# An eight-core macaron block: router weights loaded between the halves of x, softmax sums taken by TensorE, two clears moved to ScalarE

## The chip, the cores and the metric

The kernel runs on the 8 cores of one Trainium2 chip. Each core works by itself from its own inputs and writes its own share of the output; nothing is exchanged between cores. The metric is the time of one execution on the device in microseconds (us), that of the slowest core.

## The reference

Two sequences of 1024 tokens with 128 features go through three residual steps: a feed-forward block with routing, an attention block, and the feed-forward block again.

```python
x = x + 0.5 * ffn(layernorm(x), ...)
x = x + attn(layernorm(x), ...)
x = x + 0.5 * ffn(layernorm(x), ...)

# ffn: weights = x @ router_w + router_b; of the tokens the 127 best by weight are taken
topv, topi = jax.lax.top_k(weights, 128)
sel_mask = weights > topv[:, -1]
sel_idx = sort(topi[:, :127])
hn = rmsnorm(x_sel, ln1)
q, kk = rope(heads(hn @ wq)), rope(heads(hn @ wk)); v = heads(hn @ wv)   # 16 heads of 8
a = softmax(q @ kk.T / sqrt(8) + m_sel)
x1 = x_sel + (a @ v) @ wo
x2 = x1 + gelu(rmsnorm(x1, ln2) @ w1) @ w2                    # 128 -> 512 -> 128
out = zeros.at[sel_idx].set(x2 * w_sel) + x * (1 - sel_mask)

# attn: causal attention over all 1024 tokens, 16 heads of 8, rope, a linear layer behind it
```

The routing, the gathering and the attention among the 127 chosen tokens are in this text called the feed-forward block, or ffn(0) and ffn(1) for its two uses.

## The kernel before

Four cores share one sequence; each computes the whole of it except the last layer, of which it keeps 32 of 128 columns. The 1024 tokens lie as 8 blocks of 128 (partition = token in a block), in two halves of 4 blocks: half 1 is blocks 4 to 7, half 0 blocks 0 to 3. Everything is in plain 32-bit floats but for the long attention. The instruction streams of the five engines are written by hand and meet in semaphores; each engine takes its own stream in order. In the trace SyncE is SP (its DMA issues SPq), TensorE PE (PEld its weight loads), VectorE DVE, ScalarE ACT and GpSimd POOL.

The order of the work: loads; LayerNorm and router weights of all tokens; their ranks by comparing every pair (`compare`, L662); ffn(0) on the chosen 127; LayerNorm and the long attention over 1024 tokens (some 140 us, by a planned order of steps, untouched by the change); then the ranks again and ffn(1).

**Loads** (L371 to L381). SP issues all of them in one queue: x half 1, x half 0, router weight `rw` (512 bytes for each partition, broadcast), router bias `rb` (4 bytes for each partition), then the rope frequencies and positions, the mask, the weights. `loaded_r` counts `rw` and `rb` together.

**Start of VectorE** (L796 to L806). `moments` (L633 to L641) gives mean and variance of the 4 blocks of one half as `bn_stats`, `bn_aggr` and two small operations, and releases `mv_ready`. `products` (L647) gives x minus mean, times `rw`, summed along the row; `router` (L654, L655) multiplies it by 1/sigma and adds `rb`. Before: moments of half 1, moments of half 0, wait for `loaded_r`, then products and router of half 1, products and router of half 0, and `compare` on all 8 blocks. GpSimd makes 1/sigma (`deviations`, L521, L523) after each half's moments, then runs `angles` (L494 to L516: a chain of some 17 small operations on the rope angles, with a sine and cosine by ScalarE in the middle, L926). After these it fills `ones_row`, and clears `vs` (128x512, L552) and `v_set` (128x4096, L553) and sets one column of 32 of `v_set` to 1 (L554). `vs` is the padded V of the chosen tokens, `v_set` that of all tokens; both are filled later, in a part of their columns, by ScalarE (L952, L1013). ScalarE normalises the tokens (L915), loads the sine table, makes sine and cosine, loads the exponential's table (L930) and then waits for `ht_ps`, the transposed chosen tokens.

**ffn, up to the scores.** TensorE counts ranks from `cmp` (`ranks`, with `keep_warm` matmuls on ones between them, which feed nothing), VectorE adds them (`rcol`, L680) and builds 8 one-hot matrices of slots (`slots_t`, L682); TensorE gathers the chosen tokens by 8 products with them; VectorE copies them out (`xs`, L691); TensorE turns them, ScalarE scales them (`ht`, L935), and TensorE makes Q and K.

**ffn, the attention of the chosen** (16 heads in 4 groups q = 0 to 3 of 4 heads). VectorE adds the mask to the scores of a head and takes its maximum (L731); ScalarE takes the exponential and, by `accum_out`, its sum along the row (L956), for which the program has a second instruction, the read of the accumulator. VectorE inverts the sums of a group (`prob_rec`, 128x4, L744). TensorE turns the probabilities (`prob_turned`, L1167), VectorE copies them to SBUF (`turned`, L737; the last group is ScalarE's, L964). TensorE then lays 1/sum out along the queries, by 4 products of the broadcast `prob_rec` with the identity (L1175), and takes 4 products of `vs` with the turned probabilities (L1182). VectorE copies the 1/sum block (128x128) to SBUF (L749) and multiplies the outputs by it (L751, `normalise_chosen`). The order on VectorE is invert 0, turn 0, invert 1, turn 1, normalise 0, invert 2, turn 2, normalise 1, invert 3, normalise 2, normalise 3; on TensorE prob_turned 0, the turning of the slots, prob_turned 1, outputs 0, prob_turned 2, outputs 1, prob_turned 3 and 4, outputs 2, outputs 3. The four normalised groups go through `wo`, a sum with `xs` gives `x1` (L762), and the hidden layer follows.

Of the kernel before, what the change touches and what calls it, by code (L numbers as in the profile page):

```python
# [10 lines left out]
BATCH, T, D, H = 2, 1024, 128, 16  # L11
SHARE = CORES // BATCH
OWN = D // SHARE
HD = D // H
# [158 lines left out]
def build(nc, x_d, masks_d, pos_d, rw_d, rb_d, fqkv_d, fwo_d, fw1_d, fw2_d, ln1_d, ln2_d,  # L173
# [5 lines left out]
    with ctx:  # L179
# [74 lines left out]
        nmx, prob_sum, prob_rec = (sb(n, [128, H]) for n in ("nmx", "prob_sum", "prob_rec"))  # L254
# [71 lines left out]
        prob_rec_ready, o_ps, o_rec_ready, ot_ready = sem("prob_rec_ready"), sem("o_ps"), sem("o_rec_ready"), sem("ot_ready")  # L326
# [41 lines left out]
        def _(sp):  # L368
# [4 lines left out]
            for h in (1, 0):  # L373
                load(loaded_x[h], (half(xa, h), half(x_d, h)))
            load(loaded_r, (rw[:], rw_d.partition_broadcast(128)), (rb[:], rb_d.partition_broadcast(128)))
            load(loaded_p, (invf[:], invf_d.partition_broadcast(128)), (pos_i[:], pos_d))
# [73 lines left out]
        def _(gp):  # L450
# [101 lines left out]
            P.memset(vs[:].rearrange("p h w -> p (h w)"), 0.0).then_inc(vs_clear, 1)  # L552
            step(P.memset(v_set[:].rearrange("p n h w -> p (n h w)"), 0.0))  # L553
            P.memset(v_set[:, :, :, HD].rearrange("p n h -> p (n h)"), 1.0).then_inc(v_set_clear, 1)  # L554
# [66 lines left out]
        def _(ve):  # L621
# [49 lines left out]
            def ffn(f):  # L671
# [68 lines left out]
                def sums_inverted(q):  # L740

                    hs = slice(HG * q, HG * q + HG)
                    ve.wait_ge(exp_ready, 5 * f + (q + 1 if q < 3 else 5))
                    V.reciprocal(prob_rec[:, hs], prob_sum[:, hs]).then_inc(prob_rec_ready, 1)  # L744

                def normalise_chosen(q):

                    ve.wait_ge(o_ps, G * f + q + 1)
                    V.tensor_copy(o_rec[:, q], bank(OUTPUTS[q], 128, 256)).then_inc(o_rec_ready, 1)  # L749
# [3 lines left out]
                for q in range(3):  # L753
                    sums_inverted(q)
                    turned(q)
                    if q:
                        normalise_chosen(q - 1)
                sums_inverted(3)
# [39 lines left out]
            for n in range(2):  # L798
                moments(0, n, xa, 1 - n)
            ve.wait_ge(loaded_r, 16 * 2)  # L800
            for n in range(2):
                products(1 - n, xa)
                router(0, n, 1 - n)
# [106 lines left out]
        def _(ac):  # L910
# [7 lines left out]
            def ffn(f):  # L918
# [12 lines left out]

                ac.wait_ge(ht_ps, f + 1)
# [21 lines left out]
                for h in range(H):  # L954
                    ac.wait_ge(mx_ready, H * f + h + 1)
                    last = A.activation(prob[:, h, 0:KEEP], sc[:, h, 0:KEEP], ACT.Exp, bias=nmx[:, h:h + 1], scale=-1.0,  # L956
                                        accum_out=prob_sum[:, h:h + 1])
# [559 lines left out]
```

## Time and profile before

| | us |
|---|---|
| median of 3 executions | 239.96 |
| lowest and highest of the 3 | 239.89, 240.45 |
| the profiled execution, its own time | 240.51 |
| its span on the slowest core (core 3) | 238.8 |
| spans of the 8 cores | 236.2 to 238.8 |

The profile is that of one execution. A span runs from the first to the last instruction of a core; the execution's own time is 1.7 us above the longest span. On core 3 PE is busy for 90% of the span, DVE for 75%, ACT for 54% and POOL for 29%. Starts are given in us from the span's start. In a timeline a row is start, length, engine, line, operation, output and inputs, shapes, and the count of instructions that are merged in it; in brackets stands how long the engine was idle ahead of it, and what released it.

### The profile page before, as it was taken

How to read it: one execution, taken by the hardware profiler on the slowest of the kernel's cores; microseconds unless marked ns; L12 is line 12 of the kernel's file. 1: busy time of each engine (PE TensorE's matmuls, PEld its weight loads, DVE VectorE, ACT ScalarE, POOL GpSimd, SP SyncE). 2: the span in 40 equal slices, each digit the busy share in tenths (PEclk: the TensorE clock that was granted, in tenths of full speed). 3: DMA queues.
4: the chain of work that ended last, by engine and by line, in shares of the span. 5: the costliest groups of instructions: out<-in, count | busy, mean ns of one | idle time of the engine just before them, and what ended most of it. 6: DMA issues, size and time to landing. Idle time of an engine off the chain costs nothing.

```text
span 238.8 us, 5000 instructions; the slowest of 8 cores (236.2 to 238.8 us)
## 1 busy us (share of the span) xinstructions
PE 215.8 (90%) x1781; PEld 117.7 (49%) x1781; DVE 178.4 (75%) x599; ACT 128.3 (54%) x303; POOL 68.6 (29%) x135
## 2 busy tenths in 40 slices
PE   6576999898885999999999999999999999789995
PEld 2336967653342433424354344345445655377672
DVE  6898587464875899999979969878840188886943
ACT  3630278304450035817957858767879953205931
POOL 4884290022563104130023023014115451005000
PEclk9996799999997799999999999999999999999999
DMA  3992000000257432303101001000000000000000
GB/s 99 244 308 63 0 3 3 0 0 0 69 154 207 121 100 59 110 0 109 45 5 49 0 5 51 3 0 5 2 6 0 3 1 3 0 0 3 1 3 22
DMA packets 6774, 11.08 MB, mean 46 GB/s; under 512 B 2172, under 2 KB 4572, under 8 KB 6493
## 3 DMA queue, kind: packets, MB, share of 16 engines
q1 hardware_dynamic: 6749, 10.76, 15.1%
q8 instruction: 14, 0.23, 0.4%
q14 instruction: 11, 0.09, 0.1%
HBM read 8.86 MB, written 1.70 MB: 44 GB/s over the span
## 4 chain that ended last, share of the span: by engine, by line
PE 64%; DVE 16%; ACT 7%; DMA 4%; issue 4%; SPq 3%; POOL 2%; DVEq 0%
PE psum L1079 44%; PE psum L1395 14%; DVE parts_cmp L662 4%; ACT shared L956 4%; DVE hidden L868 3%; DMA rb<-in_rb 2%; DVE slots_t L682 2%; DMA k<-qk_parts 2%; PE psum L1167 1%; PE psum L1409 1%; DVE scr L647 1%; SPq L418 1%; POOL rstd L521 1%; SPq L397 1%; PE psum L1175 1%
## 5 line engine op out<-in xcount | busy, mean ns | idle before, releaser
L868 DVE CUSTOM_DVE_ANT_0 hidden<-psum,diagmask 128x128 bf16<-128x128 f32 (+7 forms) x128 | 89.0, 754 | 13.5 <-PE psum L1079 7.3
L1039 ACT ACTIVATE shared<-psum 128x512 f32<-128x512 f32 x108 | 56.8, 607 | 12.0 <-PE psum L1079 11.5
L1079 PE MATMUL psum<-k,q 72*128 72x512 bf16 (+1 forms) x192 | 51.6, 341 | 4.3 <-DMA k<-qk_parts 3.4
L1079 PE MATMUL psum<-q,k 75*128 75x512 bf16 (+2 forms) x192 | 46.7, 327 | 0.3 <-DVE rope_c L881 0.3
L1079 PE MATMUL psum<-ones 128*128 128x512 bf16 x121 | 36.3, 412 | 2.1 <-DVE ones L796 2.1
L1079 PEld LDWEIGHTS psum<-k,q 72*128 72x128 bf16 x192 | 15.6, 100 | 28.9 <-DVE mx L868 16.6
L1395 PE MATMUL psum<-shared,v 128*32 128x256 f32 (+1 forms) x480 | 28.6, 362 | 0.2 <-ACT rope_c L1056 0.2
L1079 PEld LDWEIGHTS psum<-q,k 75*128 75x128 bf16 x192 | 16.7, 97 | 19.8 <-ACT shared L1039 5.3
L593 POOL TENSOR_SCALAR_AFFINE_SELECT shared<-shared 128x512 f32<-128x512 f32 x24 | 14.9, 634 | 31.2 <-ACT shared L1039 30.2
L1039 ACT ACTIVATE parts_cmp<-psum 128x512 f32<-128x512 f32 x36 | 19.2, 602 | 2.8 <-PE psum L1079 2.6
L1395 PEld LDWEIGHTS psum<-shared,v 128*32 128x32 f32 x480 | 13.0, 109 | 11.7 <-issue 4.6
L1079 PEld LDWEIGHTS psum<-ones 128*128 128x128 bf16 x121 | 11.9, 105 | 12.6 <-issue 4.3
L604 POOL CAST max_of<-mx 128x16 bf16<-128x16 f32 x8 | 1.6, 196 | 48.4 <-DVE mx L868 41.5
L1050 ACT ACTIVATE shift<-psum 48x128 bf16<-48x128 f32 x8 | 2.1, 267 | 23.1 <-PE psum L1079 23.1
L662 DVE SCALAR_TENSOR_TENSOR parts_cmp<-psum,xn,later 128x512 bf16<-128x512 f32 (+7 forms) x16 | 12.0, 813 | 0.7 <-PE psum L1093 0.7
L956 ACT ACTIVATE shared<-shared,nmx 128x127 f32<-128x127 f32 x32 | 12.3, 386 | 0.1
L528 POOL TENSOR_TENSOR rs<-ms,neghalf 128x1 f32<-128x1 f32 x4 | 2.3, 564 | 32.0 <-DVE ms L668 32.0
L915 ACT ACTIVATE xn<-xa,nmr,rstd 128x128 f32<-128x128 f32 x16 | 6.5, 482 | 8.3 <-POOL nmr L523 8.3
L521 POOL TENSOR_TENSOR rstd<-veps,neghalf 128x4 f32<-128x4 f32 x6 | 6.2, 1038 | 16.2 <-DVE veps L641 16.2
L868 DVE DVE_READ_ACCUMULATOR2_ANT mx<- 128x1 f32 x128 | 10.7, 83 | 0.0
L1395 PE MATMUL psum<-parts_cmp,v 128*32 128x256 f32 (+1 forms) x160 | 10.3, 362 | 0.0
L1079 PE MATMUL psum<-xn,slots_t 128*128 128x141 f32 x32 | 6.3, 371 | 4.0 <-DVE slots_t L682 4.0
(202 smaller groups left out, 324.5 us busy)
## 6 DMA issues: line engine op xcount, KB each, us to landing
q<-qk_parts SPq DMA_DIRECT2D x24, 96.0 KB
k<-qk_parts SPq DMA_DIRECT2D x24, 96.0 KB
qk_parts<-parts_cmp SPq DMA_DIRECT2D x12, 128.0 KB, 2.4
masks<-in_masks SPq DMA_DIRECT2D x1, 1024.0 KB, 9.1
rope_c<-in_rope SPq DMA_DIRECT2D x1, 1024.0 KB
xa<-in_x SPq DMA_DIRECT2D x2, 256.0 KB, 3.0
fw<-in_fw SPq DMA_DIRECT2D x2, 256.0 KB, 6.4
fwo<-in_fwo SPq DMA_DIRECT2D x1, 256.0 KB, 5.5
```

Source lines behind the costliest of these rows:

```text
L397: sp.dma_start(q_set[HD * PARTS * a:HD * PARTS * (a + 1), g, h].rearrange("p j t -> p (j t)"), src.unsqueeze(1).to_broadcast([HD, PARTS, H ...
L418: sp.dma_start(qk_scr[which, h, :, :, p].rearrange("g d j t -> (g d) j t"), parts[:, which, p, cols]).then_inc(stored_parts[which][h][p], 16)
L521: P.tensor_tensor(half(rstd, h), half(veps, h), neghalf[:, 0:HB], ALU.pow).then_inc(rstd_ready, 1)
L593: last = P.affine_select(out=v, in_=v, compare_op=ALU.is_ge, fill=0.0, base=0, pattern=[[0, HG], [1, 128]], channel_multiplier=-1)
L662: V.scalar_tensor_tensor(cmp[:, CMP_AT[k]:CMP_AT[k + 1]], wrow[:, 128 * k:T], xn[:, k, AUX_W:AUX_W + 1], later[:, 0:T - 128 * k], ALU.is_l ...
L682: V.tensor_scalar(slots_t[:, k], iota_row[:], rcol[:, k:k + 1], None, ALU.is_equal).then_inc(slots_t_ready, 1)
L868: V.tensor_tensor_reduce(out=junk_v[:, x % 3, 0:n], in0=psum[:, first_bank:first_bank + (n + 511) // 512].rearrange("p a c -> p (a c)")[:, ...
L915: last = A.activation(xn[:, k, 0:D], x[:, k], ACT.Identity, bias=nmr[:, k:k + 1], scale=rstd[:, k:k + 1])
L956: last = A.activation(prob[:, h, 0:KEEP], sc[:, h, 0:KEEP], ACT.Exp, bias=nmx[:, h:h + 1], scale=-1.0, accum_out=prob_sum[:, h:h + 1])
L1039: A.activation(p_buf[e % CHUNKS_KEPT][:, n * m:n * m + n, 0:512 // n], bank(BANK_OF["st", e, m][0]).rearrange("p (j q) -> p j q", j=n), AC ...
L1079: return M.matmul(out, w, m, start=start, stop=stop)
L1395: last = M.matmul(psum[VW * j:VW * j + VW, OUTPUT_BANK, q:q + hi - lo], v_set[:, kb, HG * g + j], p_buf[e % CHUNKS_KEPT][:, j, lo:hi], sta ...
```

## The change

Three edits. The load of `rw` and `rb` is issued between the halves of x, and VectorE waits for it right after the moments of half 1: products of half 1, moments of half 0, router of half 1, products and router of half 0. The clears of `vs` and `v_set` and the setting of its ones are taken from GpSimd and given to ScalarE behind `early_exp`, as activations that read `ones_set` (bf16). In both ffn the exponentials have no `accum_out`; the sums come from TensorE, by 4 products of ones with the turned probabilities in place of those with `prob_rec`, behind the wait for the turned probabilities; the four small inversions go, and the copy of the 128x128 block becomes its reciprocal. Declarations that fall away with `prob_sum` and `prob_rec` are left out here.

```diff
@@ -370,9 +370,9 @@
                 for dst, src in pairs:
                     sp.dma_start(dst, src).then_inc(done, 16)
 
-            for h in (1, 0):
-                load(loaded_x[h], (half(xa, h), half(x_d, h)))
+            load(loaded_x[1], (half(xa, 1), half(x_d, 1)))
             load(loaded_r, (rw[:], rw_d.partition_broadcast(128)), (rb[:], rb_d.partition_broadcast(128)))
+            load(loaded_x[0], (half(xa, 0), half(x_d, 0)))
             load(loaded_p, (invf[:], invf_d.partition_broadcast(128)), (pos_i[:], pos_d))
             load(loaded_m, (masks[:], masks_d))
             load(loaded_f, (ln1[:], ln1_d), (ln2[:], ln2_d), (fqkv[:], fqkv_d), (fwo[:], fwo_d), (fw1[:], fw1_d), (fw2[:], fw2_d))
@@ -549,9 +549,6 @@
             angles()
             P.memset(ones_row[:], 1.0)
 
-            P.memset(vs[:].rearrange("p h w -> p (h w)"), 0.0).then_inc(vs_clear, 1)
-            step(P.memset(v_set[:].rearrange("p n h w -> p (n h w)"), 0.0))
-            P.memset(v_set[:, :, :, HD].rearrange("p n h -> p (n h)"), 1.0).then_inc(v_set_clear, 1)
             ffn(0)
             for h in range(2):
                 deviations(2 + h, h)
@@ -737,25 +734,17 @@
                     V.tensor_copy(pt[0:KEEP, HG * q:HG * q + HG],
                                   psum[0:KEEP, TURNED[q]].rearrange("p (h k) -> p h k", k=128)).then_inc(pt_ready_v, 1)
 
-                def sums_inverted(q):
-
-                    hs = slice(HG * q, HG * q + HG)
-                    ve.wait_ge(exp_ready, 5 * f + (q + 1 if q < 3 else 5))
-                    V.reciprocal(prob_rec[:, hs], prob_sum[:, hs]).then_inc(prob_rec_ready, 1)
-
                 def normalise_chosen(q):
 
                     ve.wait_ge(o_ps, G * f + q + 1)
-                    V.tensor_copy(o_rec[:, q], bank(OUTPUTS[q], 128, 256)).then_inc(o_rec_ready, 1)
+                    V.reciprocal(o_rec[:, q], bank(OUTPUTS[q], 128, 256)).then_inc(o_rec_ready, 1)
                     ve.wait_ge(o_rec_ready, G * f + q + 1)
                     V.tensor_tensor(ot[:, q], bank(OUTPUTS[q], 0, 128), o_rec[:, q], ALU.mult).then_inc(ot_ready, 1)
 
                 for q in range(3):
-                    sums_inverted(q)
                     turned(q)
                     if q:
                         normalise_chosen(q - 1)
-                sums_inverted(3)
                 normalise_chosen(2)
                 normalise_chosen(3)
                 ve.wait_ge(x1_ps, f + 1)
@@ -795,12 +784,13 @@
 
             V.memset(ones_set[:], 1.0).then_inc(ones_set_ready, 1)
             V.memset(later[:], 1.0).then_inc(later_set, 1)
-            for n in range(2):
-                moments(0, n, xa, 1 - n)
+            moments(0, 0, xa, 1)
             ve.wait_ge(loaded_r, 16 * 2)
-            for n in range(2):
-                products(1 - n, xa)
-                router(0, n, 1 - n)
+            products(1, xa)
+            moments(0, 1, xa, 0)
+            router(0, 0, 1)
+            products(0, xa)
+            router(0, 1, 0)
             ve.wait_ge(consts_ready, 1)
             for n in range(2):
                 compare(0, n)
@@ -929,6 +919,13 @@
                     ac.wait_ge(trig_ready, 2)
                     A.activation(early_exp[:], red2[:, 0, 0:1], ACT.Exp)
 
+                    A.activation(vs[:].rearrange("p h w -> p (h w)"), ones_set[:, 0:H * VW], ACT.Copy, scale=0.0).then_inc(vs_clear, 1)
+                    for k in range(0, NB, 2):
+                        A.activation(v_set[:, k:k + 2].rearrange("p n h w -> p (n h w)"), ones_set[:], ACT.Copy,
+                                     scale=0.0).then_inc(v_set_clear, 1)
+                    ac.wait_ge(v_set_clear, NB // 2)
+                    A.activation(v_set[:, :, :, HD].rearrange("p n h -> p (n h)"), ones_set[:, 0:NB * H], ACT.Copy).then_inc(v_set_clear, 1)
+
                 ac.wait_ge(ht_ps, f + 1)
                 if f == 0:
                     ac.wait_ge(loaded_f, 16 * 6)
@@ -953,8 +950,7 @@
                              scale=rs[:, 0:1]).then_inc(vs_ready, 1)
                 for h in range(H):
                     ac.wait_ge(mx_ready, H * f + h + 1)
-                    last = A.activation(prob[:, h, 0:KEEP], sc[:, h, 0:KEEP], ACT.Exp, bias=nmx[:, h:h + 1], scale=-1.0,
-                                        accum_out=prob_sum[:, h:h + 1])
+                    last = A.activation(prob[:, h, 0:KEEP], sc[:, h, 0:KEEP], ACT.Exp, bias=nmx[:, h:h + 1], scale=-1.0)
                     if h % HG == HG - 1 or h == H - HG // 2 - 1:
                         last.then_inc(exp_ready, 1)
 
@@ -1009,7 +1005,7 @@
 
             def values(h):
                 ac.wait_ge(v_ps, h + 1)
-                ac.wait_ge(v_set_clear, 1)
+                ac.wait_ge(v_set_clear, NB // 2 + 1)
                 A.activation(half(v_set, h)[:, :, :, 0:HD].rearrange("p n h w -> p (n h) w"),
                              bank(h).rearrange("p (x w) -> p x w", w=HD), ACT.Copy).then_inc(v_ready, 1)
 
@@ -1169,15 +1165,13 @@
 
                 def outputs(q):
 
-                    pe.wait_ge(prob_rec_ready, G * f + q + 1)
-                    for j in range(HG):
-                        h = HG * q + j
-                        M.matmul(psum[VW * j:VW * j + VW, OUTPUTS[q], 128:256], prob_rec[:, h:h + 1].to_broadcast([128, VW]), ident[:],
-                                 start=True, stop=True)
                     if q < 3:
                         pe.wait_ge(pt_ready_v, 3 * f + q + 1)
                     else:
                         pe.wait_ge(pt_ready_a, 2 * (f + 1))
+                    for j in range(HG):
+                        M.matmul(psum[VW * j:VW * j + VW, OUTPUTS[q], 128:256], ones_row[0:KEEP, 0:VW], pt[0:KEEP, HG * q + j],
+                                 start=True, stop=True)
                     for j in range(HG):
                         last = M.matmul(psum[VW * j:VW * j + VW, OUTPUTS[q], 0:128], vs[0:KEEP, HG * q + j], pt[0:KEEP, HG * q + j],
                                         start=True, stop=True)
```

## Rows read from the trace of the kernel before

**Rows 1.** Span and mean granted clock of one of the eight cores.
```profile
core 5: 238.4 us, clock 0.968
```

**Rows 2.** Core 3, pieces of the chain that ended last: start, length, what.
```profile
2.22 5.17 DMA rb<-in_rb
...
10.53 6.00 DVE parts_cmp L662 x16
...
17.16 2.96 DVE slots_t L682
```

**Rows 3.** Core 3, timeline, the moments of the two halves.
```profile
3.54 0.87 DVE L633 BATCH_NORM_STATS2 stats<-xa 128x6 f32<-128x128 f32 x4 [0.46 <-DMA xa<-in_x]
...
5.01 0.87 DVE L633 BATCH_NORM_STATS2 stats<-xa 128x6 f32<-128x128 f32 x4
```

**Rows 4.** DMA issues: size of each, us from issue to landing.
```profile
xa<-in_x SPq DMA_DIRECT2D x2, 256.0 KB, 3.0
```

**Rows 5.** Core 3, timeline of 9 to 26 us: POOL and ACT around the clears.
```profile
9.02 0.37 POOL L523 TENSOR_TENSOR nmr<-nmean,rstd 128x4 f32<-128x4 f32 x1
...
16.43 0.20 ACT L930 ACTIVATE early_exp<-red 128x1 f32<-128x1 f32 x1
...
16.53 3.51 POOL L553 MEMSET v<- 128x4096 f32 x1
...
25.83 0.37 ACT L935 ACTIVATE ht<-psum,ln 128x128 f32<-128x128 f32 x1 [9.20 <-PE psum L1191]
```

**Rows 6.** Core 3, timeline, the slots and `ht` of ffn(1).
```profile
209.29 1.66 DVE L682 TENSOR_SCALAR slots_t<-iota_row,rcol 128x128 f32<-128x128 f32 x8
...
213.01 0.37 ACT L935 ACTIVATE ht<-psum,ln 128x128 f32<-128x128 f32 x1 [7.81 <-PE psum L1191]
```

**Rows 7.** Core 3, windows: busy of PE, PEld, DVE, ACT, POOL, granted clock, DMA share, GB/s.
```profile
20.00:21.00 1.00, 0.83 (x3) 0.83 (x4) 1.00 (x7) 0.00 (x0) 0.39 (x2) 0.50 0.19 51
```

**Rows 8.** Core 6, timeline: the slots and `ht`.
```profile
19.99 1.67 DVE L682 TENSOR_SCALAR slots_t<-iota_row,rcol 128x128 f32<-128x128 f32 x8
...
23.72 0.37 ACT L935 ACTIVATE ht<-psum,ln 128x128 f32<-128x128 f32 x1 [7.07 <-PE psum L1191]
```

**Rows 9.** ACT groups, shapes apart: busy us, mean ns, idle before.
```profile
L956 ACT ACTIVATE shared<-shared,nmx 128x127 f32<-128x127 f32 x32 | 12.3, 386 | 0.1
...
L983 ACT ACTIVATE diagmask<-ones 128x1024 bf16<-128x1024 bf16 x1 | 1.1, 1056 | 0.0
```

**Rows 10.** Core 3, timeline, the attention of the chosen in ffn(0), ACT and DVE.
```profile
29.06 1.27 ACT L943 ACTIVATE shared<-kt,headmask 128x128 f32<-128x128 f32 x4
...
37.49 0.29 DVE L749 COPY shared<-psum 128x128 f32<-128x128 f32 x1
...
38.42 0.69 DVE L737 COPY shared<-psum 127x512 f32<-127x512 f32 x1 [0.23 <-PE psum L1167]
...
40.34 0.29 DVE L749 COPY shared<-psum 128x128 f32<-128x128 f32 x1 [0.61 <-PE psum L1182]
...
40.87 0.28 DVE L749 COPY shared<-psum 128x128 f32<-128x128 f32 x1
...
41.19 0.29 DVE L751 TENSOR_TENSOR umask<-psum,shared 128x128 f32<-128x128 f32 x1
```

**Rows 11.** DVE groups, shapes apart: the two reciprocals.
```profile
L879 DVE RECIPROCAL zrec<-psum 128x16 f32<-128x16 f32 x8 | 2.0, 254 | 8.9 <-PE psum L1409 8.7
...
L744 DVE RECIPROCAL prob_rec<-prob_sum 128x4 f32<-128x4 f32 x8 | 1.3, 168 | 0.0
```

**Rows 12.** Core 5, timeline: the products, the slots and `ht`.
```profile
8.48 0.35 DVE L647 SCALAR_TENSOR_TENSOR scr<-xa,mv,rw 128x128 f32<-128x128 f32 x1 [1.34 <-DMA rb<-in_rb]
...
18.94 3.20 DVE L682 TENSOR_SCALAR slots_t<-iota_row,rcol 128x128 f32<-128x128 f32 x8
...
25.61 0.37 ACT L935 ACTIVATE ht<-psum,ln 128x128 f32<-128x128 f32 x1 [8.21 <-PE psum L1191]
```

**Rows 13.** Core 6, windows, a stretch of the ranks.
```profile
10.70:17.50 6.80, 5.73 (x33) 3.02 (x35) 6.69 (x23) 3.57 (x7) 5.38 (x17) 0.50 0.72 195
```

More of the change, by code:

```diff
@@ L253, in build @@
         ms, rs = (sb(n, [128, 2]) for n in ("ms", "rs"))
-        nmx, prob_sum, prob_rec = (sb(n, [128, H]) for n in ("nmx", "prob_sum", "prob_rec"))
+        nmx = sb("nmx", [128, H])
         umask = sb("umask", [128, MB, 128])
@@ L325, in build @@
         pt_ps, pt_ready_v, pt_ready_a = sem("pt_ps"), sem("pt_ready_v"), sem("pt_ready_a")
-        prob_rec_ready, o_ps, o_rec_ready, ot_ready = sem("prob_rec_ready"), sem("o_ps"), sem("o_rec_ready"), sem("ot_ready")
+        o_ps, o_rec_ready, ot_ready = sem("o_ps"), sem("o_rec_ready"), sem("ot_ready")
         x1_ps, x1_ready, x1t_ps, x1t_ready, rs_row_ps, hid_ps = sem("x1_ps"), sem("x1_ready"), sem("x1t_ps"), sem("x1t_ready"), sem("rs_row_ps"), sem("hid_ps")
```

## The prediction

> **What bounds the kernel now.** I read the spans of the cores first: they lie from 236.2 (core 6) over 238.4 [rows 1] to 238.8 (core 3), no core waits for another, and the slowest one counts. Then the chain of waits on core 3 [rows 2]: up to 26 us it runs through a DMA, VectorE and TensorE in turn, through 140 us of attention that the change doesn't touch, and then through ffn(1). So each of the three edits lies on the chain, and a gain or a loss at the start, up to the chosen tokens' attention, passes on one to one. Third come timelines of the start, of the clears, of the end of the chosen tokens' attention, and of two cores that could become the slowest.
>
> **Part 1, the loads.** The bias lands at 2.22 + 5.17 = 7.39 [rows 2] and the compares begin at 10.53: 3.12 us for products and router of both halves. The moments of a half take 1.5 us (3.54 to 5.01, [rows 3]), so both are done at some 6.6, ahead of the bias: the second half's moments cost nothing now, since the wait for the bias hides them. Behind the change they follow the bias, and that cover is gone: the compares begin 3.12 + 1.5 = 4.65 us after it lands. The edit breaks even only if the bias lands 1.5 earlier. How much earlier is not in the trace. It is issued one slot earlier, 1.77 in place of 2.22, and passes a transfer of 256 KB. Moments of half 0 began at 5.01 without a wait [rows 3], so its landing trailed that of half 1 by at most 1.5, of which 0.45 is the issue: passing it is worth 0 to 1.0. I take the middle, 0.95 in all (both ends lie equally near): the bias lands at 6.45, the compares begin 0.55 later than before, between 0 and 1.05. Below 0 I leave out for the sum: it would need more than the whole place of the half. The half that now goes last is issued at about 2.25 instead of 1.3 and is needed at 6.45 + 1.2 = 7.65; with the 3.0 of its kind [rows 4] it lands near 5.3, and 2 us more are hidden too. SP has the same number of issues ahead of the positions and the mask, so those stay.
>
> GpSimd is moved as well: mean and variance of half 0 come at 6.45 + 1.2 + 1.5 = 9.15 rather than 6.6, 1/sigma and its product take 1.3, so the angles start at 10.5 where they started at 9.39 [rows 5], and ScalarE is through with `early_exp` at 17.7 instead of 16.63.
>
> **Part 2, the clears.** The clear of `v_set` holds POOL from 16.53 to 20.04 [rows 5], and just there the first `slots_t` takes 2.96 us [rows 2] where all 8 take 1.66 in ffn(1) [rows 6]. From the slots' start to `ht` it is 25.83 - 17.16 = 8.7 us in ffn(0) and 213.01 - 209.29 = 3.7 in ffn(1). Core 6, whose slots start at 19.99 when the clear is over, needs 3.7 in ffn(0) too [rows 8]. So 5.0 us are to be had: 2.8 of blocked slots, and 2.2 of a TensorE that stood idle meanwhile and then ran at the lower clock of 1.2 GHz [rows 7]. With slots at 17.16 + 0.55 = 17.7, `ht` could be taken at 21.4. But ScalarE now clears first: 4 pieces of 1024 columns, 1.06 each by the one row of that size [rows 9] less 0.1 of overlap, are 3.8; the 512 columns of `vs`, the 128 of the ones and the wait between them I put at 0.8 from the slope of those rows. From 17.7 that lasts to 22.3, and `ht` stands behind it in ScalarE's stream, 0.9 later than its data. So `ht` moves from 25.83 to 22.3: 3.5 us gained on core 3. If the pieces cost 0.85 or 1.06 with no overlap, it is 3.9 or 3.1. GpSimd's next work is at 25 us or later, so freeing it gives nothing more.
>
> **Part 3, the sums.** Without the read of the accumulator an exponential starts every 0.29 us (the four copies of L943, 1.27 us for 3 steps and a last one of 0.4, [rows 10]) instead of 0.386 [rows 9], so the 16 end 1.4 us earlier. TensorE issues as many products as before, 8 passes for each group, only behind the turned probabilities. VectorE loses four inversions of 128x4, 0.17 each, but its copy of 128x128 becomes a reciprocal of 128x128. Two reciprocals stand in the trace: 4 elements 168 ns, 16 elements 254 ns [rows 11], which is 7.2 ns an element, while a copy of 128 takes only 290. On that line 128 elements take 168 + 124 x 7.2 = 1060 ns; the bounds are the copy's 290 (if the step between the two rows comes from PSUM or the stride and not from the elements) and 8 times the 16-element row, 2030. I take 1060, the line through the rows of the operation itself.
>
> Then VectorE is the bound of the stage. A copy with its product takes 0.53 from one pair to the next (40.34 to 40.87, [rows 10]), with the reciprocal 0.53 + 0.77 = 1.30. The first pair starts at 37.49 as before, since the first turn stands behind the maxima; then pair 0, turn 2 (the 0.69 of its row less 0.08 of overlap, 0.61), and pairs 1, 2, 3 follow without a gap: the last product ends at 37.49 + 4 x 1.30 + 0.61 + 0.08 = 43.4, where it ended at 41.48 [rows 10]. So 1.9 us are lost in each ffn, 3.8 in both, and the faster exponentials are hidden behind VectorE.
>
> The Trainium skill (VectorE: DVE Perf Modes, First, the fixed hardware budget) says that this engine divides iteratively with a repeat count of 8. At 8 cycles of 0.96 GHz an element, an estimate from that page, the 128 elements would add 112 x 8.33 ns to the 16-element row, 1190 ns in all, and the loss would be 4.8 for both ffns rather than 3.8. The rows' 7.2 ns leans the same way: against the change.
>
> **Sum.** Core 3: 238.8 - 3.5 + 3.8 = 239.1. Core 5: its products started at 8.48 [rows 12], so with the bias 0.95 earlier ScalarE's stream (2.7 for products and moments, 1.3 for 1/sigma, 7.2 from 9.39 to 16.63, 4.6 of clears) gives `ht` at 23.4 against 25.61, 2.2 gained: 238.4 - 2.2 + 3.8 = 240.0. Core 6: it had no blocked slots, so its slots at 19.99 [rows 8] come 0.55 later and nothing is gained: 236.2 + 0.5 + 3.8 = 240.5. Its slots were so late since TensorE counted the ranks at half clock, 1.2 GHz, for 6.8 us [rows 13], after standing nearly still; the change lets it stand still some 0.6 longer ahead of the first turned weights, so I expect one or more cores in this case again. The slowest is then at 240.5, 1.7 over the 238.8 of before. On the profiled execution's 240.51 that gives 242.2; it lies 0.55 over the median of 239.96, and on the median it gives 241.7.
>
> **Rivals.** (a) The reciprocal costs what the copy costs. For it: copy and product of 128 columns take the same 0.29 [rows 10], so VectorE goes by columns there, and the 16-element reciprocal alone reads PSUM with a stride. Against it: it takes 1.5 times the 4-element one, where 12 columns more should show nothing. Then the faster exponentials decide: turn 2 at 38.0, pairs 2 and 3 from about 39.5 on, the last product near 40.7, 0.8 us gained in each ffn, and core 6 ends at 236.2 + 0.5 - 1.6 = 235.1: 3.7 under before, 236.3 on the median, faster. The sign turns where the reciprocal takes about 0.8 us. Chance 0.12.
> (b) The bias lands 1.5 or more earlier and no core counts its ranks at the lower clock. Then the slowest is core 5, by 0.6 less: 239.4, or 240.6 on the median, no change that counts. The bias's row speaks neither way; that core 6 fell to the lower clock early speaks against. Chance 0.13, with 0.3% on either side of it.
> (c) The lower clock spreads: the longer still stretch at 7.5 to 9.7 us, and TensorE's thin work while VectorE divides, bring 1.2 GHz into the ranks of a late core or into its hidden layer. Such a stretch cost the 2.2 us of part 2; core 5 then ends at 242.2, which is 243.4 on the median. It decides wherever TensorE, not VectorE, is what the chain waits for. Chance 0.15.
> (d) The forecast, VectorE dividing as the bound, 3.8 lost against 2 to 3.5 gained: 0.60.
>
> **The numbers.** A measurement of this kernel can tell some 0.3%, 0.7 us, from no change. The forecast is 241.7. Its own bounds are -0.6 and +0.5 for the bias, 0.4 either way for the clears, and +1.0 up for a longer division; with (c) the range reaches to 243.8, and down to 239.2 for (b). Left out are (a) and the tails. Faster: (a) and a little of (b), 0.14. Same: most of (b) and the low edge of (d), 0.14. Slower: 0.72.
>
> **What would show it.** In the profile after: `rb` landing at 6 to 7 us and the compares at 10.5 to 11.6; the first `slots_t` short, all 8 in 1.7; ScalarE's four clears up to 22.3 and `ht` right behind them; reciprocals L749 at about 1.06 us and back to back on VectorE; the exponentials at 0.29. The forecast is wrong in its core if these reciprocals take under 0.8, wrong in size if `ht` comes before 21.5 or after 24 on most cores.

## The result and the profile after

| | before | after |
|---|---|---|
| median of the executions run side by side, us | 240.44 | 242.5 |
| ratio after to before, 95% interval | | 1.0075 (1.0052 to 1.0099) |
| profiled execution: own time, span of the slowest core | 240.51, 238.8 | 243.14, 241.4 |
| span of the slowest core, median over executions | 238.5 to 238.9 (beside the experiments) | 240.7 |
| span of the median core, median over executions | 237.3 to 237.6 (beside the experiments) | 237.6 |

The changed kernel is slower by 0.75%. One of the eight executions of either kernel ran in a slower state of the chip (254.5 and 255.8 us); it stands in the medians of the first row, not in the ratio and the spans. The last two rows say where to look: the typical core lost at most 0.3 us, the slowest one 1.8 to 2.2. The spans of the cores, in the profiled execution after:

```profile
core 2: 241.4 us, clock 0.971
core 3: 238.0 us, clock 0.986
...
core 7: 237.0 us, clock 0.978
```

So core 3 is compared with core 3 of before first, and core 2 is read as the one that now counts. The timeline of core 3 (start, length, engine, line, operation; in brackets the idle time ahead and its releaser):

```profile
6.72 0.35 DVE L644 SCALAR_TENSOR_TENSOR scr<-xa,mv,rw 128x128 f32<-128x128 f32 x1 [1.62 <-DMA rb<-in_rb]
...
7.82 0.87 DVE L630 BATCH_NORM_STATS2 stats<-xa 128x6 f32<-128x128 f32 x4
...
11.19 0.74 DVE L659 SCALAR_TENSOR_TENSOR parts_cmp<-psum,xn,later 128x512 bf16<-128x512 f32 x1
...
17.72 0.20 ACT L920 ACTIVATE early_exp<-red 128x1 f32<-128x1 f32 x1
17.82 1.66 DVE L679 TENSOR_SCALAR slots_t<-iota_row,rcol 128x128 f32<-128x128 f32 x8
17.83 0.61 ACT L922 ACTIVATE vs<-ones 128x512 f32<-128x512 bf16 x1
...
18.35 3.88 ACT L924 ACTIVATE v<-ones 128x1024 f32<-128x1024 bf16 x4
...
22.26 0.42 ACT L927 ACTIVATE v<-ones 128x128 f32<-128x128 bf16 x1
22.49 0.34 ACT L932 ACTIVATE ht<-psum,ln 128x128 f32<-128x128 f32 x1
...
34.99 0.29 DVE L742 TENSOR_TENSOR umask<-psum,shared 128x128 f32<-128x128 f32 x1
35.20 0.68 DVE L734 COPY shared<-psum 127x512 f32<-127x512 f32 x1
35.80 0.95 DVE L740 RECIPROCAL shared<-psum 128x128 f32<-128x128 f32 x1
36.78 0.29 DVE L742 TENSOR_TENSOR umask<-psum,shared 128x128 f32<-128x128 f32 x1
36.99 0.95 DVE L740 RECIPROCAL shared<-psum 128x128 f32<-128x128 f32 x1
...
40.03 0.29 DVE L751 TENSOR_TENSOR x<-psum,xs 128x128 f32<-128x128 f32 x1 [0.58 <-PE psum L1075]
```

To see here: the bias releases VectorE at 6.72, the second half's moments follow the products, and the compares begin at 11.19 where they began at 10.53 [rows 2]. All eight `slots_t` take 1.66 in all, where the first alone took 2.96 [rows 2]. ScalarE's clears go without a gap from 17.83, and `ht` stands right behind them, at 22.49 instead of 25.83 [rows 5]. In the attention of the chosen, VectorE has no idle time in a pair of reciprocal and product, which comes every 1.19 us. From the first exponential (29.49) to `x1` it is 10.54 us; it was 9.15 (32.91 to 42.06). The groups of that stage, operations kept apart by shape (busy us, mean ns, idle ahead):

```profile
L953 ACT ACTIVATE shared<-shared,nmx 128x127 f32<-128x127 f32 x32 | 9.5, 386 | 0.1
...
L740 DVE RECIPROCAL shared<-psum 128x128 f32<-128x128 f32 x8 | 7.6, 949 | 0.0
```

Thirty-two exponentials are now 9.5 us of ScalarE where they were 12.3 [rows 9]: one starts every 0.29 us. Core 3 gained 3.3 us up to `ht`, lost 1.4 in ffn(0) and as much in ffn(1), and ends at 238.0, 0.8 earlier than before. Core 2 ends last. Its timeline, its chain of waits, and four stretches (length; busy of PE, PEld, DVE, ACT, POOL with counts; granted clock; DMA share; GB/s):

```profile
8.41 0.35 DVE L644 SCALAR_TENSOR_TENSOR scr<-xa,mv,rw 128x128 f32<-128x128 f32 x1 [3.23 <-DMA rb<-in_rb]
...
10.75 0.87 DVE L630 BATCH_NORM_STATS2 stats<-xa 128x6 f32<-128x128 f32 x4 [1.17 <-DMA xa<-in_x]
...
14.14 0.74 DVE L659 SCALAR_TENSOR_TENSOR parts_cmp<-psum,xn,later 128x512 bf16<-128x512 f32 x1
...
22.21 0.17 DVE L677 TENSOR_TENSOR rcol<-psum,before_row 128x8 f32<-128x8 f32 x1 [1.89 <-PE psum L1075]
...
26.15 0.37 ACT L932 ACTIVATE ht<-psum,ln 128x128 f32<-128x128 f32 x1 [0.52 <-PE psum L1185]
```

```profile
2.21 8.52 DMA xa<-in_x
...
15.40 6.72 PE psum L1075 x55
```

```profile
4.00:5.00 1.00, 1.00 (x3) 0.30 (x2) 0.93 (x8) 0.00 (x0) 0.70 (x5) 1.00 0.05 10
5.00:6.00 1.00, 1.00 (x4) 0.40 (x3) 0.17 (x2) 0.00 (x0) 0.79 (x4) 1.00 0.16 14
8.00:9.00 1.00, 0.00 (x0) 0.00 (x0) 0.59 (x5) 0.99 (x3) 0.00 (x0) 1.00 1.14 200
12.60:19.40 6.80, 6.21 (x30) 3.29 (x31) 6.73 (x26) 3.29 (x8) 5.14 (x17) 0.50 0.97 294
```

The half of x that goes last is on the chain: issued at 2.21, landed at 10.73. Its moments wait for it, and the compares begin 2.95 us after core 3's (1.7 of that from a bias that is later here, 1.2 from the half). From 4 to 6 us, with the small packets of weight and bias ahead of that half, the DMA moves only 10 and 14 GB/s. From 6 to 10 us it moves 98 to 224 GB/s in each microsecond, 680 KB in all, and the half's 256 KB still land at 10.73: loads issued behind it, the mask of 1024 KB first, pass in that time as well. From 12.60 on TensorE, which had stood still from 7.5 to 12.8, counts the ranks at half its clock, 1.2 GHz: from compares to `rcol` 8.07 us where core 3 needs 6.43. So core 2's slots are 4.6 us behind core 3's: 1.7 by the bias, 1.2 by the half, 1.6 by the clock. Over the eight cores, landings in us from the span's start, read from each core's trace:

| | before | after |
|---|---|---|
| bias | 6.89 to 8.46, median 7.3 | 5.72 to 6.71 on six cores, 8.27, 8.38 |
| half of x sent last | 4.47 to 5.49 | 6.46 to 7.61 on six cores, 9.01, 10.73 |
| compares begin | 10.07 to 11.57, median 10.45 | 10.27 to 11.21 on six cores, 12.77, 14.14 |
| `ht` | 23.72 to 25.83 | 21.56 to 22.53 on six cores, 24.28, 26.15 |

### The profile page after: what moved, and what is told of

It is laid out like the page before. It is cut to its first block, busy times and chain, and to the rows that moved or that the text cites. A ratio compares the mean times of both kernels' runs of the same rounds, so it can differ in the third digit from the quotient of the medians.

```text
span 241.4 us, 4963 instructions; the slowest of 8 cores (237.0 to 241.4 us)
## 1 busy us (share of the span) xinstructions
PE 216.4 (90%) x1781; PEld 116.1 (48%) x1781; DVE 179.8 (74%) x591; ACT 130.1 (54%) x277; POOL 64.1 (27%) x132
## 4 chain that ended last, share of the span: by engine, by line
PE 64%; DVE 18%; DMA 5%; issue 4%; SPq 3%; ACT 3%; POOL 2%; DVEq 0%
PE psum L1075 45%; PE psum L1389 14%; DMA xa<-in_x 4%; DVE shared L740 3%; DVE hidden L858 3%; DMA k<-qk_parts 2%; DVE parts_cmp L659 2%; DVE slots_t L679 1%; DVE stats L630 1%; SPq L418 1%; PE psum L1403 1%; DVE shared L734 1%; DVE umask L742 1%; POOL rstd L521 1%; SPq L397 1%
## 5 line engine op out<-in xcount | busy, mean ns | idle before, releaser
L1075 PE MATMUL psum<-k,q 72*128 72x512 bf16 (+1 forms) x192 | 50.7, 334 | 3.3 <-DMA k<-qk_parts 2.3
L1075 PE MATMUL psum<-ones 128*128 128x512 bf16 x121 | 38.3, 432 | 2.1 <-DVE ones L785 2.1
L1389 PE MATMUL psum<-parts_cmp,v 128*32 128x256 f32 (+1 forms) x160 | 10.3, 362 | 0.0
L953 ACT ACTIVATE shared<-shared,nmx 128x127 f32<-128x127 f32 x32 | 9.5, 386 | 0.1
L1089 PE MATMUL psum<-ident,xn 128*128 128x128 f32 x16 | 3.5, 355 | 6.8 <-DVE xn L652 6.8
## 6 DMA issues: line engine op xcount, KB each, us to landing
masks<-in_masks SPq DMA_DIRECT2D x1, 1024.0 KB, 10.3
```

Source lines behind the costliest of these rows:

```text
L1075: return M.matmul(out, w, m, start=start, stop=stop)
L1089: last = M.transpose(columns_of(h, k), xn[:, HB * h + k, AUX_W:AUX_W + 1].to_broadcast([128, 128]), ident[:])
L1389: last = M.matmul(psum[VW * j:VW * j + VW, OUTPUT_BANK, q:q + hi - lo], v_set[:, kb, HG * g + j], p_buf[e % CHUNKS_KEPT][:, j, lo:hi], sta ...
```

## The experiments

All ratios are to the kernel before, run on the same chip beside them. "Slowest" and "median core" are spans, each a median over executions; beside before's 238.5 to 238.9 and 237.3 to 237.6.

| | ratio, 95% interval | slowest | median core |
|---|---|---|---|
| e1_loads | 1.0123 (1.0077 to 1.0169) | 241.6 | 239.0 |
| e2_clears | 0.995 (0.9922 to 0.9978) | 237.7 | 234.5 |
| e3_sums | 1.0136 (1.0096 to 1.0176) | 241.6 | 240.4 |
| e4_without_loads | 1.0024 (0.9989 to 1.006) | 239.8 | 237.3 |
| e5_copy | 0.9861 (0.9815 to 0.9907) | 235.5 | 234.1 |
| e6_accum | 1.0061 (1.0033 to 1.0088) | 239.9 | 237.9 |
| e7_clears_packed | 0.994 (0.9923 to 0.9958) | 237.3 | 235.9 |
| e8_after_packed | 1.0085 (1.006 to 1.011) | 241.0 | 238.6 |
| e9_late_clears | 0.9909 (0.9879 to 0.9938) | 236.8 | 233.7 |
| e10_second_queue | 0.9985 (0.9966 to 1.0004) | 238.4 | 236.9 |
| e11_row | 0.9805 (0.9782 to 0.9828) | 234.0 | 232.9 |

The first three are the three edits alone. Their ratios sum to 2.1% lost, the whole change lost 0.75%: the parts act on one another, as shown under e1 and e2, and don't add up.

**e1_loads**: before, with the loads' order and VectorE's order alone.

```diff
-            for h in (1, 0):
-                load(loaded_x[h], (half(xa, h), half(x_d, h)))
+            load(loaded_x[1], (half(xa, 1), half(x_d, 1)))
             load(loaded_r, (rw[:], rw_d.partition_broadcast(128)), (rb[:], rb_d.partition_broadcast(128)))
+            load(loaded_x[0], (half(xa, 0), half(x_d, 0)))
...
-            for n in range(2):
-                moments(0, n, xa, 1 - n)
+            moments(0, 0, xa, 1)
             ve.wait_ge(loaded_r, 16 * 2)
+            products(1, xa)
+            moments(0, 1, xa, 0)
```

> The kernel before with the loads' order and VectorE's order alone. Theory (the second half of x, now behind the small packets of rw and rb, lands at 6.5 to 10.7 us, and the slowest core is the one where it lands last): most cores 0.3 to 1 us longer, one core 2 to 3 us longer, the ratio 1.005 to 1.012. The prediction's part 1 (the second half hidden, compares 0.55 later): ratio 1.002 to 1.004. Rival (the edit gains by VectorE's shorter wait): ratio under 1.

Alone it costs 1.2%. Its slowest core, 7, by the timeline (the last line is GpSimd's clear):

```profile
8.21 0.35 DVE L647 SCALAR_TENSOR_TENSOR scr<-xa,mv,rw 128x128 f32<-128x128 f32 x1 [3.15 <-DMA rb<-in_rb]
...
11.58 0.87 DVE L633 BATCH_NORM_STATS2 stats<-xa 128x6 f32<-128x128 f32 x4 [2.19 <-DMA xa<-in_x]
...
14.96 0.74 DVE L662 SCALAR_TENSOR_TENSOR parts_cmp<-psum,xn,later 128x512 bf16<-128x512 f32 x1
...
21.59 3.51 POOL L553 MEMSET v<- 128x4096 f32 x1
```

The same picture as core 2 of the changed kernel: a late bias, then 2.19 us more for the half of x behind it. On all eight cores that half lands at 6.6 or later. Part of the 1.2% is a cost that the whole change doesn't have. GpSimd's stream moves with the loads, so its clear of `v_set` ends at 20.4 to 25.1 here (median 21.3), where it ended at 19.7 to 20.8 before (median 19.9), and it is still in VectorE's way: the eight `slots_t` take 2.8 to 4.9 us on every core. The median core loses 1.6 us.

**e2_clears**: before, with the clears moved to ScalarE.

```diff
-            P.memset(vs[:]..., 0.0).then_inc(vs_clear, 1)
-            step(P.memset(v_set[:]..., 0.0))
...
+                    for k in range(0, NB, 2):
+                        A.activation(v_set[:, k:k + 2]..., ones_set[:], ACT.Copy, scale=0.0).then_inc(v_set_clear, 1)
```

> The kernel before with the clears on ScalarE alone. Theory: slots_t no longer blocked, all 8 in 1.7 us, ht at 21.3 to 22 us on the cores that had it at 25.8, a core that counts its ranks at 1.2 GHz stays at ht 23.7; the slowest core some 2.5 us shorter, ratio 0.988 to 0.991. Rival (the 5 us of before came from the clock alone): slots_t short but ht hardly earlier, ratio 0.997 to 1.

The median core gains 2.8 us, the slowest 1.2 and the time 0.5%, half of what I expected: one core of the profiled execution ends at 239.1, the others at 232.7 to 236.0. That core, 4:

```profile
10.79 0.35 DVE L644 SCALAR_TENSOR_TENSOR scr<-xa,mv,rw 128x128 f32<-128x128 f32 x1 [3.48 <-DMA rb<-in_rb]
...
22.13 0.17 DVE L677 TENSOR_TENSOR rcol<-psum,before_row 128x8 f32<-128x8 f32 x1 [2.04 <-PE psum L1083]
```

The bias landed at 10.77 there, by the old order of loads. In the kernel before, a late core lost little by it up to about 20 us, for `slots_t` is blocked anyway till the clear ends, at 19.7 to 20.8 on the eight cores (20.04 on core 3 [rows 5]). With the clear gone, the core whose bias is latest decides.

**e3_sums**: before, with the sums by TensorE and the reciprocal of 128x128. **e4_without_loads**: the changed kernel with the loads' and VectorE's old order.

```diff
-                    V.tensor_copy(o_rec[:, q], bank(OUTPUTS[q], 128, 256)).then_inc(o_rec_ready, 1)
+                    V.reciprocal(o_rec[:, q], bank(OUTPUTS[q], 128, 256)).then_inc(o_rec_ready, 1)
```

> The kernel before with the sums by TensorE alone. Theory (VectorE dividing is the bound, first exponential to x1 10.5 us instead of 9.15): 1.4 us lost in each ffn, 2.8 in both, ratio 1.0115. Rival (a) of the prediction, reciprocal as cheap as the copy: 1.6 us gained, ratio 0.993.

> The kernel after without its first part. Theory: the sum of the two other edits, 2.5 gained and 2.8 lost, ratio 0.999 to 1.003, and no core beyond 239.5. Rival (the loads' order costs nothing): ratio 1.0075 as the kernel after.

e3 costs 1.4%: 3.1 us on the median core, and 10.53 us from the first exponential to `x1`. In e4 the median core stands where it stood before (237.3): the clears' gain and the sums' loss cancel. Its slowest core is again one with a late bias (10.50 us, span 240.4, where I expected none beyond 239.5). What is left between e4 and the whole change, 0.5% and 0.9 us on the slowest core, goes to the loads' order; the two intervals overlap, so it is e1 that shows that this order costs something.

**e5_copy** and **e6_accum**: the changed kernel with a copy in the reciprocal's place, which leaves out the division of the softmax, so that its output is not the block's, and with the read of the accumulator put back, unused.

```diff
-                    V.reciprocal(o_rec[:, q], bank(OUTPUTS[q], 128, 256)).then_inc(o_rec_ready, 1)
+                    V.tensor_copy(o_rec[:, q], bank(OUTPUTS[q], 128, 256)).then_inc(o_rec_ready, 1)
```

```diff
-                    last = A.activation(..., ACT.Exp, bias=nmx[:, h:h + 1], scale=-1.0)
+                    last = A.activation(..., ACT.Exp, bias=nmx[:, h:h + 1], scale=-1.0, accum_out=prob_sum[:, h:h + 1])
```

> The kernel after with the copy of 128x128 put back in place of its reciprocal; the division of the chosen tokens' outputs is left out (they are multiplied by the sum). Theory (VectorE dividing costs the stage): L740 0.29 us instead of 0.95, first exponential to x1 8.3 to 8.6 us instead of 10.5, 2 us less in each ffn, some 4 us less than the kernel after, ratio to before 0.989 to 0.994. Rival (the stage is bound by TensorE's products, now behind the turned probabilities): under 1 us less in each, ratio over 1.

> The kernel after with accum_out put back on the exponentials, its result unused. Theory (the faster exponentials are hidden behind VectorE): exponentials 0.386 apart again, first exponential to x1 unchanged or up to 0.3 us longer, ratio 1.0075 to 1.010. Rival (the exponentials are on the path, and the change gained there what it lost elsewhere): 1.4 us longer in each ffn, ratio near 1.019.

VectorE at the end of the stage in e5 (core 3), then the two groups of the exponentials in e6:

```profile
34.97 0.29 DVE L740 COPY shared<-psum 128x128 f32<-128x128 f32 x1
...
36.18 0.29 DVE L740 COPY shared<-psum 128x128 f32<-128x128 f32 x1 [0.60 <-PE psum L1176]
...
37.97 0.29 DVE L751 TENSOR_TENSOR x<-psum,xs 128x128 f32<-128x128 f32 x1 [0.58 <-PE psum L1075]
```

```profile
L953 ACT ACTIVATE shared<-shared,nmx 128x127 f32<-128x127 f32 x32 | 12.4, 390 | 0.1
L953 ACT ACTIVATION_READ_ACCUMULATOR shared<-shared,nmx 128x1 f32 x32 | 6.0, 189 | 0.0
```

With the copy VectorE waits for TensorE again (0.60), the stage takes 8.72 us instead of 10.54, and the kernel is 1.4% faster than before, a little more than expected. The two stages give 3.6 us, and the median core gains 3.5. The slowest gains 5.2; that ratio stands on three executions, and what it has beyond the stages is not explained. With the accumulator back, the exponentials are as slow as ever (12.4 us of ScalarE) and the stage is only 0.1 longer, the kernel no slower: their gain was hidden behind the reciprocals.

**e7_clears_packed** and **e8_after_packed**: e2 and the changed kernel with weight and bias as one transfer of 516 bytes for each partition, to see whether the second transfer, of 4 bytes for each, is what comes late.

```diff
-            load(loaded_r, (rw[:], rw_d.partition_broadcast(128)), (rb[:], rb_d.partition_broadcast(128)))
+            load(loaded_r, (rwb[:], rw_d.partition_broadcast(128)))
```

> The clears on ScalarE alone, the bias packed behind the router weight so that one transfer of 516 bytes for each partition takes the place of 128 packets of 512 and 128 of 4. Theory (the slowest core is the one where the 4-byte packets land last, at 8 to 10.8 us): the weight lands at 5.5 to 7.4 on all cores, no core with slots beyond 19, spans 232.5 to 235, ratio 0.976 to 0.984 where the clears alone gave 0.995. Rival (a core's DMA is late by itself, whatever is sent): some core still lands at 8 or later and ends near 238, ratio 0.993 or more.

> The kernel after with weight and bias packed in one transfer between the halves of x. Theory (the second half of x was late since it stood behind the 4-byte packets): both halves land by 6.5 us on all cores, the weight at 5 to 6, compares at 9.8 to 10.6, no core beyond 238, ratio 0.988 to 0.995. Rival (a transfer issued third is late on some core whatever is ahead of it): second half at 7 or later on some core, ratio 1.003 or more.

Both missed. In e7 the one transfer lands at 6.2 to 10.2, on six of eight cores at 8.3 or later; in e8 it lands at 5.0 to 7.5, but the half of x behind it at 6.3 to 10.05. The issue on core 5 in e7 (KB, us from issue to landing):

```profile
rwb<-in_rw SPq DMA_DIRECT2D x1, 64.5 KB, 8.5
```

64.5 KB in 8.5 us, where 256 KB of x take 3.0 [rows 4]. It is not the number of transfers. Nor is it the number of packets, as a half of x is 128 packets too, of 2048 bytes each; what the slow loads have in common is that the packets are small and that all 128 read the same source.

**e9_late_clears**: e2 with the four clears of `v_set` behind ffn(0), where `ht` doesn't wait for them.

```diff
                     A.activation(vs[:]..., ones_set[:, 0:H * VW], ACT.Copy, scale=0.0).then_inc(vs_clear, 1)
-                    for k in range(0, NB, 2):
...
             ffn(0)
+            for k in range(0, NB, 2):
```

> The clears on ScalarE, that of v_set not ahead of ht but behind ffn(0), where ScalarE waits for the next LayerNorm. Theory: ht at slots plus 3.7 us on every core, 0.2 to 0.6 earlier than with the clears alone on the cores where the bias is early; the slowest core is one with a late bias, where ht didn't wait for the clears, so the ratio stays near 0.995. Rival (ht behind the clears holds the slowest core too): ratio 0.990 or less.

```profile
16.97 1.66 DVE L679 TENSOR_SCALAR slots_t<-iota_row,rcol 128x128 f32<-128x128 f32 x8
...
20.69 0.37 ACT L934 ACTIVATE ht<-psum,ln 128x128 f32<-128x128 f32 x1 [3.73 <-PE psum L1195]
```

On every core `ht` is 3.7 us behind the slots, as in ffn(1) [rows 6]; above it stands core 3. The median core ends at 233.7, another 0.8 us under e2's. Not all of that is shown to be the clears: in e2's profile they held `ht` on two cores alone (3.7 us behind the slots on the other six, 4.3 and 4.0 on these), and e2's biases landed later (median 8.1, here 7.5). The ratio, 0.991, lies nearer to the rival's 0.990 than to the 0.995 of the theory, and its interval overlaps e2's.

**e10_second_queue**: e9 with weight and bias issued by ScalarE, in a queue of their own, rather than behind x.

```diff
-            load(loaded_r, (rw[:], rw_d.partition_broadcast(128)), (rb[:], rb_d.partition_broadcast(128)))
...
+            A.dma_start(rw[:], rw_d.partition_broadcast(128)).then_inc(loaded_r, 16)
+            A.dma_start(rb[:], rb_d.partition_broadcast(128)).then_inc(loaded_r, 16)
```

> The same with weight and bias issued from ScalarE's queue beside the x loads. Theory A (what is late is a queue of small packets behind others): the bias lands 1 us earlier and by 7 on all cores, spans under 235.5, ratio 0.980 or less. Theory B (128 small packets are slow in themselves, in whatever queue): some core still has the bias at 8 or later, ratio 0.990 to 0.997.

```profile
8.48 0.87 DVE L629 BATCH_NORM_STATS2 stats<-xa 128x6 f32<-128x128 f32 x4 [5.40 <-DMA xa<-in_x]
```

```profile
xa<-in_x SPq DMA_DIRECT2D x2, 256.0 KB, 7.8
...
rw<-in_rw ACTq DMA_DIRECT2D x1, 64.0 KB, 7.0
rb<-in_rb ACTq DMA_DIRECT2D x1, 0.5 KB, 7.6
```

These are core 5's timeline and issues. The bias came 0.6 earlier in the median (6.8 for e9's 7.5) but still as late as 8.83, and now x is late too: the first half lands at 5.8 to 8.46, where it landed by 4.0 in e9, and nearly the whole gain of e9 is gone; the ratio lies above both expectations. The small packets hold up the large ones from another queue as well. The Trainium skill (DMA: Bandwidth & Descriptors, Issuing engines are not separate DMA queues) says that transfers of all issuing engines run on the same 16 DMA engines and interleave. By that rule a second queue can't take x out of the small packets' way, and the trace agrees.

**e11_row**: e9 with weight and bias sent as one row of 516 bytes to one partition, between the halves of x, and laid out on all partitions by a product of TensorE with a row of ones. VectorE keeps the order of before.

```diff
+            load(loaded_x[1], (half(xa, 1), half(x_d, 1)))
+            load(loaded_r, (rwb_row[:], rw_d.unsqueeze(0)))
+            load(loaded_x[0], (half(xa, 0), half(x_d, 0)))
...
+            mm(bank(5, 0, D + 1), ones_row[0:1, :], rwb_row[:]).then_inc(row_ps, 1)
...
-            ve.wait_ge(loaded_r, 16 * 2)
+            ve.wait_ge(row_ps, 1)
+            step(V.tensor_copy(rwb[:], bank(5, 0, D + 1)))
```

> Late clears, and weight and bias loaded as one row of 516 bytes in one partition between the halves of x, laid out on 128 partitions by one product of TensorE with a row of ones; VectorE keeps the order of before. Theory B: the row lands by 4 us, the second half of x by 5.5, no core has its compares beyond 10.3 or slots beyond 17.5, spans 231 to 234, ratio 0.970 to 0.978. Theory A and any cause that lies in the place of a transfer and not in its 128 packets: the second half of x lands at 7 or later on some core, ratio 0.985 or more.

The latest core, 6:

```profile
6.59 0.87 DVE L629 BATCH_NORM_STATS2 stats<-xa 128x6 f32<-128x128 f32 x4 [1.15 <-DMA xa<-in_x]
...
8.09 0.28 DVE L798 COPY rwb<-psum 128x129 f32<-128x129 f32 x1
...
11.53 0.75 DVE L658 SCALAR_TENSOR_TENSOR parts_cmp<-psum,xn,later 128x512 bf16<-128x512 f32 x1
```

This version beats both kernels, by 1.95% that of before. The row stands in the queue where the change put weight and bias, so it is its packets that differ and not its place. No core waits for the weight any more, the halves land by 6.6 (not by 5.5, as expected), and the compares begin at 9.97 to 11.53 (not by 10.3, as expected). Slowest and median core are 1.1 us apart, where e9 has 3.1. The ratio lies a little above the 0.970 to 0.978 that I expected; what makes the difference was not taken apart.

**e12_row_order**: e11 with the change's order of VectorE, products of the first half ahead of the second half's moments.

```diff
             ve.wait_ge(row_ps, 1)
             step(V.tensor_copy(rwb[:], bank(5, 0, D + 1)))
+            products(1, xa)
+            moments(0, 1, xa, 0)
```

> The kernel of e11 with the change's order on VectorE (products of half 1 ahead of the moments of half 0). Theory: with the row there at 5 us the order pays, since VectorE works while the second half of x is on its way: compares at 9.6 to 10 on all cores where e11 had 10.0 to 11.5, 0.2 to 1.5 us gained, ratio 0.974 to 0.980. Rival (the router of half 1 and GpSimd's roots, now later, take it back): ratio 0.980 or more.

There is no ratio for it, and its time stays open: the cores that end last were granted only 0.87 of the clock, in this kernel and in the kernel before beside it. Its cores with a mean granted clock of 0.97 or more ended at 231.9 to 233.6 us, those of e11 at 231.3 to 235.0. One of them, core 0:

```profile
5.69 0.29 DVE L797 COPY rwb<-psum 128x129 f32<-128x129 f32 x1 [0.64 <-PE psum L1085]
...
7.17 0.86 DVE L629 BATCH_NORM_STATS2 stats<-xa 128x6 f32<-128x128 f32 x4
...
10.54 0.74 DVE L658 SCALAR_TENSOR_TENSOR parts_cmp<-psum,xn,later 128x512 bf16<-128x512 f32 x1
```

The moments start here without a wait, and on all cores the compares begin at 10.18 to 10.55, not at 9.6 to 10 as expected. Against 9.97 to 11.53 in e11 that is a narrower spread, no earlier start of the quickest. With a weight that is there in time, the order's worth would lie in the late cores alone.

## Why the forecast held, and which step failed

**Sign and cause.** The forecast gave 241.7 on 239.96, which is 1.0073; measured were 1.0075. Its cause (d) was VectorE's reciprocals, with more lost than the clears bring. e3 shows it, where the sums alone cost 1.4%, and e5: without the division the same kernel is 1.4% faster than before, 2.1% under the changed one.

**The clears: right.** Forecast 3.5 us gained on core 3, ScalarE busy to 22.3 and `ht` right behind; measured 3.3, 22.49. The clears' pieces came 0.95 us apart. The 0.9 us for which `ht` was to stand behind them were real: on core 3 it is 4.67 us behind the slots' start, where e9 with its late clears has 3.7 on every core. The explanation by blocked slots is that of rows 5 to 8, and e2 and e9 bear it out. The Trainium skill (SBUF — State Buffer, SBUF: two separate sides) says that VectorE's two-port modes and GpSimd share one pair of ports, held exclusively for a whole instruction. The trace agrees: the first `slots_t` took 2.96 beside the clear, and all eight take 1.66 without it.

**The sums: right in kind, too large in size.** The reciprocal takes 949 ns, not 1060, so a pair 1.19 and not 1.30, and a stage lost 1.4 us and not 1.9: 2.8 in both ffns in place of 3.8. Rival (a), the price of a copy, is out. The exponentials start every 0.29 us as forecast, and e6 shows that this is worth 0.1 us a stage.

**The loads: the step that failed.** It is "with the 3.0 of its kind [rows 4] it lands near 5.3, and 2 us more are hidden too". The half of x sent last lands at 6.5 to 7.6 on six cores and at 9.0 and 10.7 on two. I had priced it by a half with nothing small ahead of it, though the change puts 128 packets of 512 bytes and 128 of 4 in front. On the six cores it is still just in time; over all eight the compares came 0.65 later than before (medians 10.45 and 11.1), for the forecast's 0.55. The bias came 0.7 earlier in the median, for 0.95, but not on the late cores: 8.27 and 8.38 us, where the two latest had 8.26 and 8.46.

The failed step and the oversized one had opposite signs. In the profiled execution the sum closes on core 2. The forecast's slowest core had its slots at 20.5 (19.99 and 0.55) and ended at 240.5; core 2 has them at 22.4. Of these 1.9 us, 1.1 is the bias, forecast at 8.26 - 0.95 = 7.3 and landed at 8.4, and 1.2 the wait for the half, less 0.3 of a shorter count of ranks. With 1.9 more for the loads and 1.0 less for the sums, 240.5 becomes 241.4, the measured span. That the forecast came so near the ratio is owed to errors that partly cancel. Core 3, without a late half, shows the oversized step alone: 238.0 for 239.1.

One profile of each kernel is a small sample of this spread. By the order of before the bias lands at a median of 7.3 to 8.2 us in five profiles (before, e2, e3, e4, e9) and by the change's at 6.2 to 6.7 in four (after, e1, e5, e6); the compares of the latest core begin at 11.6 to 13.9 and at 12.4 to 15.0. That the half sent last lands at 6.2 or later on every core holds in all four.

**Which core counts: half right.** I took core 6, late by its bias and its half clock, as the one that gains nothing from the clears, and expected its like again. So it was: three cores (0, 2 and 4) counted ranks at 1.2 GHz after the change, core 0 for 3.4 us and the others for most of the count, two of them those with a late bias. What I had not seen is that the clear on GpSimd had covered most of a late bias on any core up to about 20 us. e2 shows it by the old order of loads: 2.8 us gained on the median core, 1.2 on the slowest. Rival (b), a bias 1.5 earlier on every core and no half clock, didn't come; (c) shows on core 1 alone, at 39.7 for 3.4 us, which cost it 1.0 (from `x1` to the next LayerNorm's moments 9.47 us, where cores 3 and 5 take 8.43) and didn't set the end.

**Still open**: why the same small load lands at 6 to 7 us on some cores and at 8 to 11 on others, others each time. e7 and e10 rule out the count of transfers and the queue; that small packets to 128 partitions are the cause is shown only in that a single row, e11, doesn't have it. Whether it is their size or that all of them read one source, and how much of the late half is owed to the mask's 1024 KB behind it, no run here takes apart.

## What to carry to other kernels

An operation that waits behind a load of many small packets has a spread between cores, and on eight cores the tail counts: price a moved load by what is ahead of it in the queue, and send a row that all partitions need once, to be laid out by TensorE. A long clear can hide a late input as well as cause a wait; ask what is late next on each core, not on the one profiled. Moving a normalisation from one value a row to one a column and element multiplies the divisions: 4 times 128x4 became 4 times 128x128, on the engine that was nearly the bound.

## What the runs showed of the hardware

VectorE's reciprocal goes by the element: 254 ns for 16 [rows 11] and 949 ns for 128 in this trace is 6.2 ns for each more, where a copy of 128 takes 290 in all. The prediction's estimate of 1190 ns, worked out from the repeat count of 8 in the Trainium skill (VectorE: DVE Perf Modes, First, the fixed hardware budget), is a quarter too high here; the measurement decides.

Broadcast loads of 128 small packets (512, 516 or 4 bytes each) landed between 4.3 and 10.8 us; the DMA moved 10 to 14 GB/s in two of the stretches shown, against 294 later on the same core. 256 KB behind them took 8.5 us from issue to landing on the slowest core, against 3.0.
